# Fewer moving columns in the head sums and the router of a gated mLSTM and mixture-of-experts block

## What was changed

The head sums stream 33 columns per head in place of 99, the router streams its 8 columns in place of 96, and the tile of values loses its two spare blocks of 33 columns. The padded router weights wg_pad become one copy of the 8 columns.

```diff
-    VWIN = 3 * VW
-    LPAD = 96
+    LPAD = E
...
-        v_ext = sb("v_ext", [P, 2, (HEADS + 2) * VW], stack=cell)
+        v_ext = sb("v_ext", [P, 2, HEADS * VW], stack=cell)
...
                 for h in range(HEADS):
-                    last = nc.tensor.matmul(ps[:, 6, h * VW:h * VW + VWIN], cT[:, k, place(h) * S:(place(h) + 1) * S],
-                                            v_ext[:, k, h * VW:h * VW + VWIN], start=True, stop=True)
+                    last = nc.tensor.matmul(ps[:, 6, h * VW:(h + 1) * VW], cT[:, k, place(h) * S:(place(h) + 1) * S],
+                                            v_ext[:, k, h * VW:(h + 1) * VW], start=True, stop=True)
                 last.then_inc(h_ps, 1)
```

## The computation

```python
# x: (32, 128, 256), ctx: (32, 128, 256); 8 heads of 32; 8 experts, top 2
def _mlstm_cell(q, k, v, ...):                      # q = layernorm(x), k = v = ctx
    ...
    D_mat = jnp.exp(log_D - max_log_D)
    qk = jnp.einsum('hsd,htd->hst', qh, kh) / np.sqrt(DH)
    C = qk * D_mat
    normalizer = jnp.maximum(jnp.abs(C.sum(axis=-1, keepdims=True)), jnp.exp(-max_log_D))
    h = jnp.einsum('hst,htd->hsd', C / (normalizer + EPS), vh)
    h = h.transpose(1, 0, 2).reshape(Slen, D)
    mu = h.mean(axis=-1, keepdims=True)
    var = h.var(axis=-1, keepdims=True)
    return (h - mu) / jnp.sqrt(var + LN_EPS) * ln_scale
...
x = x + jnp.tanh(g_xattn[0]) * _L0_xattn_ref(_layernorm(x), ctx, ctx, ...)
# expert layer
logits = xt.astype(jnp.float32) @ wg.astype(jnp.float32)      # router, 256 -> 8
scores = jax.nn.softmax(logits, axis=-1)
gvals, gidx = jax.lax.top_k(scores, 2)
... # rows go to their experts, capacity 1024 each
h = jax.nn.gelu(jnp.einsum('ecd,edh->ech', disp, w1) + b1[:, None, :], approximate=False)
y = jnp.einsum('ech,ehd->ecd', h, w2) + b2[:, None, :]
x = x + jnp.tanh(g_ffn[0]) * combined(y)
```

## Baseline

| | |
|---|---|
| time, median of 3 runs | 686.01 us |
| span of the profiled execution | 682.4 us |
| PE busy | 593.8 us (87%), 4111 matmuls |
| weight loads (PEld) busy | 497.4 us (73%) |
| DVE / ACT / POOL busy | 425.2 / 280.5 / 292.7 us |
| head sums, L992 | 512 matmuls, 65.8 us, 283 ns each |

### Its profile

The page is one execution under the profiler, slowest core; times in us unless marked ns, Lnnn a source line. Parts: engine busy times, 40 slices in busy tenths (PEclk is TensorE's granted clock), DMA queues, the critical chain, the costliest instruction groups (busy, mean ns, idle before and its releaser), DMA issues.

```text
span 682.4 us, 12673 instructions
## 1 busy us (share of the span) xinstructions
PE 593.8 (87%) x4111; PEld 497.4 (73%) x4111; DVE 425.2 (62%) x883; ACT 280.5 (41%) x467; POOL 292.7 (43%) x382
## 2 busy tenths in 40 slices
PE   7997698888888623498999999999999999999993
PEld 6442566666666513477998899889988998998893
DVE  5974877777777669457638637646566385376510
ACT  2253444444444225245435424435354354244311
POOL 3412134333433416642445644664464457442333
PEclk9999989999999756679999999999999999999998
DMA  7572545445443421124262351542532623612223
GB/s 223 163 255 81 188 145 167 156 140 163 152 138 111 137 93 8 33 64 156 32 171 49 59 153 38 135 96 37 168 62 31 170 47 55 159 36 29 32 24 38
DMA packets 66111, 71.53 MB, mean 105 GB/s; under 512 B 11681, under 2 KB 61537, under 8 KB 65825
## 3 DMA queue, kind: packets, MB, share of 16 engines
q1 hardware_dynamic: 53536, 53.84, 24.2%
q0 software_dynamic: 12288, 17.05, 15.1%
q10 hardware_dynamic: 256, 0.26, 0.2%
HBM read 44.13 MB, written 18.61 MB: 92 GB/s over the span
## 4 chain that ended last, share of the span: by engine, by line
PE 56%; issue 11%; POOL 10%; DVE 7%; POOLq 1%; ACT 1%; DVEq 1%; DMA 0%; ACTq 0%
PE ps L1094 9%; PE ps L1092 9%; PE ps L1076 9%; PE ps L1093 9%; PE ps L1077 9%; PE ps L1078 9%; POOL x_rstd L619 3%; POOL h_rstd L607 2%; PE ps L1061 2%; DVE x_st L1301 2%; POOL x_var L617 1%; POOL h_var L605 1%; DVE x_mv L1310 1%; POOL colval L660 1%; POOL xg L680 1%
## 5 line engine op out<-in xcount | busy, mean ns | idle before, releaser
L692 POOL DMA_INDIRECT out_dram<-y_w,s_ix x64 | 103.3, 1614 | 161.6 <-ACT y_w L871 149.6
L1092 PE MATMUL ps<-w2h,hh 128*128 128x256 f32 x512 | 145.2, 284 | 0.0
L1094 PE MATMUL ps<-w2h,hl 128*128 128x256 f32 x512 | 144.1, 281 | 0.0
L1093 PE MATMUL ps<-w2l,hh 128*128 128x256 f32 x512 | 144.0, 281 | 0.0
L861 ACT ACTIVATE hf<-ps,b_cols 128x512 f32<-128x512 f32 x128 | 88.2, 689 | 80.5 <-PE ps L1078 79.9
L1076 PE MATMUL ps<-xh,w1h 128*128 128x512 f32 x256 | 102.1, 399 | 2.5 <-DVE xl L1543 2.5
L1077 PE MATMUL ps<-xl,w1h 128*128 128x512 f32 x256 | 101.8, 398 | 0.0
L1078 PE MATMUL ps<-xh,w1l 128*128 128x512 f32 x256 | 101.7, 397 | 0.0
L1093 PEld LDWEIGHTS ps<-w2l,hh 128*128 128x128 f32 x512 | 96.4, 188 | 0.0
L1092 PEld LDWEIGHTS ps<-w2h,hh 128*128 128x128 f32 x512 | 96.4, 188 | 0.0
L1094 PEld LDWEIGHTS ps<-w2h,hl 128*128 128x128 f32 x512 | 96.4, 188 | 0.0
(11 more groups left out here) (177 smaller groups left out, 887.3 us busy)
## 6 DMA issues: line engine op xcount, KB each, us to landing
w_raw<-in_L_ffn_w_dram SPq DMA_DIRECT2D x16, 1024.0 KB, 5.8
c_in<-in_ctx_dram SPq DMA_DIRECT2D x8, 512.0 KB, 4.6
x_in<-in_x_dram SPq DMA_DIRECT2D x8, 512.0 KB, 4.4
k_st<-kT SPq DMA_DIRECT2D x16, 256.0 KB
q_st<-qT SPq DMA_DIRECT2D x16, 256.0 KB
c_c<-in_ctx_dram SPq DMA_DIRECT2D x16, 256.0 KB, 2.6
x_c<-in_x_dram SPq DMA_DIRECT2D x16, 256.0 KB, 2.8
out_dram<-x SPq DMA_DIRECT2D x16, 256.0 KB, 2.7
```

The costliest lines, as they stand in the source:

```text
L692: nc.gpsimd.indirect_dma_start(out, bass.IndirectOffsetOnAxis(ap=s_ix[:, k, j:j + 1], axis=0), y_w[:, k, j], None, compute_op=ALU.add).the ...
L1092: nc.tensor.matmul(o, hh[:, k, m, js], w2h[:, wk, m], start=(m == 0), stop=False)
L1093: nc.tensor.matmul(o, hh[:, k, m, js], w2l[:, wk, m], start=False, stop=False)
L1094: last = nc.tensor.matmul(o, hl[:, k, m, js], w2h[:, wk, m], start=False, stop=(m == HC - 1))
```

## Forecast, written ahead of the run

The prediction took VectorE and GpSimd to bound the loop before, and TensorE wherever the clock falls. Half of 27 steps at 1.6 us more add 22 us, giving 708 us, range 685 to 742.

## On the chip

Slower: a run takes 2.1% more time than it did.

The kernel after takes 699.69 us (median of 4 runs, 698.07 to 701.09) against 685.89 us before: a ratio of 1.0207, 95% interval 1.0177 to 1.0238. It is slower by 2.1%, 13.8 us.

The account below looks back on a forecast made before the run.

Parts of the forecast that it names:

- the loop is bound by VectorE and GpSimd: Loop over 32 batches: VectorE waits for GpSimd's h_rstd in each 5.23 us step, so columns removed give nothing directly.
- the clock would fall in part of the loop: TensorE in the batch loop: fewer streamed columns lower the clock, making a step's 4.3 us of work 8.6 us.
- how much shorter a head sum becomes: Head sums in the loop: size left open, since each instruction also loads 128 columns of weights, unchanged.
- two thirds of 3.70 us at the lower clock: Sixteen head sums in a low-clock step: taking this off would leave 6.2 us of TensorE work, not 8.6.
- the 1.0 to 3.4 us that the prediction gave: Loop step at the lower clock: how far TensorE's 6.2 to 8.6 us of work exceeds the 5.23 us step.
- half of 27 at 1.6 us more, 22 us: Batch loop: half of the 27 full steps lengthen by 1.6 us each, 22 us in all.
- the stages behind the loop stay as they are: After the batch loop: these stages have matmuls of their own, so no change in time.
- The way to the other side: Batch loop: the clock holds, only the last batches give back a microsecond, 685.0 us; chance of faster 0.14.

## Afterwards

### Why the prediction was right, and which term was off

The forecast was slower, 708 us, range 685 to 742; measured were 699.69 us against 685.89, 2.1% slower.

**The main cause** is that cutting the head sums (eight small matmuls per batch, one for each head) from 99 to 33 streamed columns takes away the activity that held TensorE at 2.4 GHz in the loop over batches, while it hardly makes the head sums shorter. The granted clock of 100 to 220 us fell from 1.00 to 0.69, and at 1.2 GHz a batch costs TensorE 7.76 us where VectorE and GpSimd need 5.23. With the head sums at 99 columns and only the router cut to 8, the kernel took 686.57 us (ratio 1.0004); with the router at 96 and the head sums at 33 it took 698.97 us. With the narrow head sums kept and eight further matmuls of 248 columns per batch, whose results nobody reads, it took 687.7 us; with the same eight at 8 columns each, 693.88 us.

**The forecast said that the loop is bound by VectorE and GpSimd, so that shorter TensorE work would gain nothing.** Right. Before, VectorE waits up to 1.03 us in a step of 5.23 us for GpSimd's reciprocal root (h_rstd) before it adds up a batch's residual x. When the sums of all heads were cut to one matmul (two instructions) over the same 264 columns, TensorE's busy time fell to 29.93 of 40 us in 100 to 140 us and the step remained 5.23 us; the kernel took 684.6 us against 686.9 us beside it, a gain of 0.25% (ratio 0.9975, interval 0.9954 to 0.9995).

**It said that the clock would fall in part of the loop, because the array works less in every step.** Right, as the runs above show. The profile before did not show it, though: there the clock was 0.66 in 85 to 90 us, where TensorE had stood idle for 2.25 us. That showed that both levels were in reach of this kernel and what the lower one costs; that fewer columns would bring the fall was expected, not read from a row. The Trainium skill, "TensorE: Matmul & The Clock Gate", section "Why this matters for your kernels", tells thin matmuls to be looped without breaks or padded, since the clock otherwise oscillates. The trace agrees that it oscillates, as the clock fell ten times between 70 and 240 us and came back between; but the falls here needed no breaks, as TensorE was busy for 119.51 of the 120 us from 100 to 220 us.

**It left open how much shorter a head sum becomes with a third of the columns, and its sum allowed for two thirds of 3.70 us at the lower clock.** That did not happen. Sixteen instructions took 3.60 us with 33 columns and 3.70 us with 99, and 1.95 against 2.00 us at the full clock. What they share is the load of 128 columns of weights ahead of each; with one set of weights for all heads, two instructions and two loads for the same 264 columns, the head sums took 1.2 us at the lower clock. With the narrow head sums a low-clock step is therefore 7.76 us, 2.5 us over the 5.23 us, in the upper half of the 1.0 to 3.4 us that the prediction gave, not 1.6. The Trainium skill, "TensorE: Matmul & The Clock Gate", section "LDWEIGHTS (loading the stationary operand)", says that this load goes by its columns of weights and not by their rows. The trace before agrees: loads of float32 weights took 192 ns (median) for 128 rows by 128 columns, 187 ns for 32 by 128 and 97 ns for 128 by 16.

**The mis-sized term is the number of lengthened steps: half of 27 at 1.6 us more, 22 us.** Ten steps (distances between two residuals) are over 5.4 us against two before, so eight steps were added to the long ones and not thirteen or fourteen, and the loop from first to last residual lengthened by 14.5 us in the profiled executions (161.87 to 176.35), two thirds of the forecast 22. The 1.6 us came out by luck: the ten long steps are 1.6 us over 5.23 on average, but because most of them are only in part at the lower clock, and not because a low-clock step is that much longer. Two things keep steps short while the clock is low. The head sums of a batch ended at 184.48 us in the kernel before and were read at 186.86, so TensorE may fall behind by 2.4 us before VectorE waits for them. And at the full clock it needs 4.13 us for a batch, so each fast spell wins back 1.1 us per step. An estimate from these rows comes close. A mean clock of 0.69 over 100 to 220 us is 62% of the time at the lower level (1.00 - 0.62 x 0.50 = 0.69), and as TensorE is hardly ever idle there, a batch costs it 1 / (0.62 / 7.76 + 0.38 / 4.13) = 5.8 us on average: 0.6 us over the step, 16 us in 27 steps.

**It said that the stages behind the loop stay as they are.** Right within 1.3 us: from the last residual to the end it is 443.1 us before and 444.4 us after.

**The way to the other side**, a clock that holds, was real as a condition: where the clock held, the steps stayed at 5.23 us. It needed columns that this change takes away.

The low clock alone is not the loss. With the same 264 columns in one matmul in place of eight, leaving out seven heads' own weights, the clock was 0.83 and 0.76 in 100 to 180 us and the kernel took 684.6 us: a batch costs TensorE 5.5 us at the lower clock there, which its lead over VectorE covers. With the narrow head sums and the router at 96 columns the clock of the whole run was about the same (0.893 to 0.909, against 0.891 to 0.900) and the kernel took 698.97 us.

What stays open is why the clock falls in one batch and not in the next: runs of the kernel after with the router padded ranged from 691.36 to 701.8 us, and the falls stand at other places in each trace. Open is also why the eight added matmuls of 8 columns gave back part of the loss (693.88 against 699.69 us).

### What to carry to other kernels

Before narrowing a small matmul, ask what its time goes by: where each one loads 128 columns of weights, 33 or 99 moving columns cost nearly the same (1.95 or 2.00 us for sixteen instructions), and the wide form may be what keeps TensorE's clock up. Then price a fall by the step: take TensorE's work per step at the lower clock (here 7.76 against 4.13 us), compare it with what the other engines need, and subtract the lead that TensorE has and the pace at which it catches up. Two things took the loss away here: dummy columns, which brought back most of the clock (687.7 us), and fewer instructions for the same columns, which made the low clock harmless (684.6 us, but without the results of seven heads). Neither beat the kernel before by more than 0.25%.

### What the runs showed of the hardware

- A busy TensorE can stay at 1.2 GHz. In the kernel after, it went from 104.21 us to about 130 us without an idle stretch that the timeline shows, all at the lower clock. In each batch it ran four bf16 matmuls of 512 columns, the scores, two transposes, and the router and head sums with 8 and 33 columns. In the kernel before, where these two stream 96 and 99 columns, the clock was 1.00 from 100 to 220 us although TensorE was busy for only 99.93 of the 120 us.
- The router's four instructions took 0.61 us with 8 columns and 0.69 with 96 at the full clock, 1.02 and 1.17 us at the lower one: a twelfth of the columns for about a tenth less time.
- Eight bf16 matmuls of 8 columns, each with its own load of the same weights, took 0.35 us, and lengthened a low-clock step by 0.2 us.
